# Local attention: 32-row score tiles in compact form, small products dealt out between large ones, two buffers of normed rows, global products in score banks

## The chip, the cores and the metric

The kernel runs as one program on one core of a Trainium2 chip. The metric is device time in microseconds, the median of several executions. The engines are named as the profile names them: PE is TensorE's matmul, PEld its weight load, DVE is VectorE, ACT is ScalarE, POOL is GpSimd, SP is SyncE, which here only issues transfers. TensorE's clock is granted at one of two levels, 1.2 or 2.4 GHz; a profile gives it as a share (PEclk 0.50 or 1.00, and a mean of these over a stretch).

## The reference, cut to what matters

Eight sublayers run one after the other on x, 8 batches of 512 rows of 256 floats. Each norms its input rows, computes, norms its output and adds it to x. The change touches the first sublayer alone, an attention with 16 heads of 16 columns, in which row 0 of each batch looks at all rows (the global query), and rows 1 + 128 j to 64 + 128 j for j = 0 to 3 look at themselves (four windows of 64 rows); the rows between the windows get zeros.

```python
q, k, v = (hidden @ Wq + bq), (hidden @ Wk + bk), (hidden @ Wv + bv)    # (b, 512, 16 heads, 16)
gp   = softmax(einsum('bghd,bshd->bhgs', q[:, :1], k) * scale)          # row 0 against all rows
gctx = einsum('bhgs,bshd->bghd', gp, v)
ap   = softmax(einsum('bwqhd,bwkhd->bwhqk', qw, kw) * scale)            # 4 windows of 64 rows
ctx  = einsum('bwhqk,bwkhd->bwqhd', ap, vw)
out  = concatenate([gctx, local]) @ Wo + bo
```

## The kernel before, in words

`windowed_attention` (L217) gives each engine one instruction stream, which runs a body once per batch (`each_batch`, L60: a loop over seven batches and the last one written out); semaphores join the engines. x stays on the chip. All products are float32, and each is issued as two TensorE instructions (a transpose as one), so that "x8" in a row of the timeline is four products.

Per batch, in PE's order (L536 on): the global query's scores against all keys (L541, 16 x 512), score tiles 0 and 1 (L512), the transposes of tile 0 (L519), tile 2, the transposes of the global softmax (L549), its product with the normed rows (L556), the context of tile 0 (L531), tile 1's transposes, tile 3, the global context through Wv (L565), context 1. Then, within the same body, the next batch begins: its normed rows are transposed (L130), and queries (L483), keys (L492) and values (L503) are projected, between the rest of this batch's transposes and contexts. At the end the context is transposed (L589) and goes through Wo (L596), and PE waits until DVE has added the bias to both halves of the result (L364, `o_ready`) before the next body starts.

A score tile n is a pair of windows (wp) and one chunk of 128 channels (c), that is 8 heads. For each window the 64 keys are spread by POOL to 8 x 64 columns, each head's columns zero outside of its 16 channels (`spread_keys`, L390, factor `head8`); TensorE multiplies 128 channels of 64 queries by these 512 columns. DVE takes the maximum of each row and head and subtracts it (L297, L302), ACT takes the exponential (L415), DVE sums it (L307), PE transposes it four times 128 x 128 (L519), ACT copies that from PSUM (L419), and 16 products of 64 x 64 by 64 x 16 make the context (L531), which DVE scales by the reciprocal sums (L355).

PSUM: `psA` (two banks) serves the transposed rows, all projections, all global products, the transposed context and the output; `psS`, `psP` and `psX` have two banks each for scores, turned scores and context. There is one buffer of normed rows, `xn` (written by L118), and the global product L556 reads it, so that statistics and norm of batch i + 1 stand on DVE behind L556 of batch i (L330).

Of the kernel before, what the change touches and what calls it, by code (L numbers as in the profile page):

```python
# [11 lines left out]
P = 128  # L12
NB = 8
# [203 lines left out]
def windowed_attention(nc, g, tag, w):  # L217
# [5 lines left out]
    with ExitStack() as ctx:  # L223
        s = Common(nc, ctx, g.sems)
        a, z = NormIn(g, s, tag), NormOut(g, s, tag)
        xnT, psA = a.xnT, a.psT
        qT = s.sb(tag + "qT", [P, EC, NW, WIN + 1])
        kT = s.sb(tag + "kT", [P, EC, T])
        v_win = s.sb(tag + "v_win", [P, NW, E])
        keys = s.sb(tag + "keys", [P, 2, 2, 8 * WIN])  # L230
        sc = s.sb(tag + "sc", [P, 2, 8 * WIN])
        mx = s.sb(tag + "mx", [P, 4, 8])
        sums = s.sb(tag + "sums", [P, 4, 8])
        rinv = s.sb(tag + "rinv", [P, 4, 8])
# [10 lines left out]
        gpr = s.sb(tag + "gpr", [H0, T])  # L245
# [3 lines left out]
        gctx = s.sb(tag + "gctx", [P, EC])  # L249
        psS = [s.ps(tag + f"psS{j}") for j in range(2)]  # L250
        psP = [s.ps(tag + f"psP{j}") for j in range(2)]
        psX = [s.ps(tag + f"psX{j}") for j in range(2)]
        const = s.sem(tag + "const")
        proj_psum = s.sem(tag + "proj_psum")
        proj_ready = s.sem(tag + "proj_ready")
# [11 lines left out]
        keys_ready = s.sem(tag + "keys_ready")  # L267
# [4 lines left out]
        sum_ready = s.sem(tag + "sum_ready")  # L272
# [17 lines left out]

        @block.vector
        def _(eng):
            ve = nc.vector

            def subtract_max(i, n):
                eng.wait_ge(s_psum, i * 4 + n + 1)
                ve.tensor_reduce(mx[:, n, :], heads(psS[n % 2][:, :]), AX.X, ALU.max).then_inc(max_ready, 1)  # L297
                eng.wait_ge(max_ready, i * 4 + n + 1)
                if n >= 2:
                    eng.wait_ge(prT_psum, i * 4 + n - 1)  # L300
                    eng.wait_ge(sum_ready, i * 4 + n - 1)
                ve.tensor_tensor(heads(sc[:, n % 2, :]), heads(psS[n % 2][:, :]), spread(mx[:, n, :], WIN),  # L302
                                 ALU.subtract).then_inc(sub_ready, 1)

            def row_sums(i, n):
                eng.wait_ge(exp_ready, i * 4 + n + 1)
                ve.tensor_reduce(sums[:, n, :], heads(sc[:, n % 2, :]), AX.X, ALU.add).then_inc(sum_ready, 1)  # L307

            def first_query(n):
                for c in range(EC):  # L310
                    eng.wait_ge(proj_ready, n * 6 + c + 1)
# [3 lines left out]
            def body(i, more):  # L315
                eng.wait_ge(g_psum, i + 1)
                ve.tensor_reduce(gmx[:, :], psA[0][0:H0, :], AX.X, ALU.max).then_inc(g_max, 1)
                eng.wait_ge(g_max, i * 2 + 1)
                ve.tensor_scalar(gneg[:, :], gmx[:, :], -SCALE0, None, ALU.mult).then_inc(g_max, 1)
                subtract_max(i, 0)  # L320
                subtract_max(i, 1)
                eng.wait_ge(g_exp, i + 1)
                ve.reciprocal(ginv[:, :], gsum[:, :]).then_inc(g_norm, 1)
                eng.wait_ge(g_norm, i * 2 + 1)
                ve.tensor_scalar(gpr[:, :], gexp[:, :], ginv[:, 0:1], None, ALU.mult).then_inc(g_norm, 1)
                row_sums(i, 0)
                subtract_max(i, 2)
                row_sums(i, 1)
                if more:
                    eng.wait_ge(gx_psum, i + 1)  # L330
                    a.statistics(eng, i + 1)
                subtract_max(i, 3)
                if more:
                    a.normalise(eng, i + 1)
                row_sums(i, 2)

                eng.wait_ge(gc_psum, i + 1)
                ve.tensor_tensor(gdiag[:, :, :], psA[1][:, 0:EC * H0].rearrange("p (c h) -> p c h", c=EC),
# [6 lines left out]
                row_sums(i, 3)  # L345
                eng.wait_ge(sum_ready, i * 4 + 4)
                ve.reciprocal(rinv[:, :, :], sums[:, :, :]).then_inc(inv_ready, 1)
                eng.wait_ge(inv_ready, i + 1)
                eng.wait_ge(x_psum, i + 1)
                for b in range(2):  # L350

                    out = ctxs[:, :, :].rearrange("p a (m b d) -> p a m b d", b=2, d=D0)[:, :, :, b, :]
                    inv = rinv[:, :, :].rearrange("p (a c) (m b) -> p a c m b", a=2, b=2)[:, :, :, :, b]
                    for wp in range(WPAIRS):
                        ins = ve.tensor_tensor(  # L355
                            out[:, wp, :, :].rearrange("p (c m) d -> p c m d", c=EC),
                            psX[b][:, wp * P:(wp + 1) * P].rearrange("p (c m d) -> p c m d", c=EC, d=D0),
                            inv[:, wp, :, :].unsqueeze(3).to_broadcast([P, EC, 4, D0]), ALU.mult)
                    ins.then_inc(ctx_ready, 1)
                if more:  # L360
                    first_query(i + 1)
                for j in range(2):
                    eng.wait_ge(o_psum, i * 2 + j + 1)
                    ve.tensor_tensor(o[:, 2 * j:2 * j + 2, :], psA[j][:, :], w["bo"][:, :], ALU.add).then_inc(o_ready, 1)  # L364
                eng.wait_ge(o_ready, i * 2 + 2)
                z.vector(eng, i, lambda t: o[:, t, :], o_psum, 2)
# [3 lines left out]
            eng.wait_ge(const, 2)  # L370
            a.vector(eng, 0, first=True)
            eng.wait_ge(g.weights[w["sem"]], w["count"])
            first_query(0)
            each_batch(eng, body)

# [4 lines left out]
        @block.gpsimd  # L380
        def _(eng):
            def spread_keys(i, n):
                wp, c = divmod(n, 2)
                eng.wait_ge(proj_ready, i * 6 + 3 + c)
                if n >= 2:
                    eng.wait_ge(s_psum, i * 4 + n - 1)
                for k in range(2):
                    at = (2 * wp + k) * P + 1
                    kw = kT[:, c, at:at + WIN].unsqueeze(1).to_broadcast([P, 8, WIN])
                    nc.gpsimd.tensor_tensor(heads(keys[:, n % 2, k, :]), kw, spread(w["head8"][:, :], WIN),  # L390
                                            ALU.mult).then_inc(keys_ready, 1)

            def body(i, more):
                spread_keys(i, 2)
                spread_keys(i, 3)
                if more:
                    a.gpsimd(eng, i + 1)
                    eng.wait_ge(s_psum, i * 4 + 4)
                    spread_keys(i + 1, 0)
                    spread_keys(i + 1, 1)  # L400
                z.gpsimd(eng, i)
            eng.wait_ge(g.weights[w["sem"]], w["count"])
            z.gpsimd_start(eng)
            a.gpsimd(eng, 0)
            spread_keys(0, 0)
            spread_keys(0, 1)
            each_batch(eng, body)

        @block.scalar
        def _(eng):  # L410
            sc_e = nc.scalar

            def exponent(i, n):
                eng.wait_ge(sub_ready, i * 4 + n + 1)
                sc_e.activation(sc[:, n % 2, :], sc[:, n % 2, :], ACT.Exp, scale=SCALE0).then_inc(exp_ready, 1)  # L415

            def turned(i, n):
                eng.wait_ge(prT_psum, i * 4 + n + 1)
                sc_e.copy(prT[:, n % 2, :], psP[n % 2][:, :]).then_inc(prT_ready, 1)  # L419

            def queries(n):
                for c in range(EC):
                    eng.wait_ge(proj_psum, n * 6 + c + 1)
                    sc_e.activation(qT[:, c, :, :].rearrange("p w n -> p (w n)"), psA[c][:, 0:NW * (WIN + 1)],
                                    ACT.Identity, bias=w["bq"][:, c:c + 1]).then_inc(proj_ready, 1)

            def all_keys(n):
                for c in range(EC):
                    eng.wait_ge(proj_psum, n * 6 + c + 3)
                    sc_e.activation(kT[:, c, :], psA[c][:, :], ACT.Identity,  # L430
                                    bias=w["bk"][:, c:c + 1]).then_inc(proj_ready, 1)

            def values(n):
                for j in range(2):
                    eng.wait_ge(proj_psum, n * 6 + j + 5)
                    sc_e.copy(v_win[:, 2 * j:2 * j + 2, :], psA[j][:, :]).then_inc(proj_ready, 1)

            def body(i, more):
                eng.wait_ge(g_max, i * 2 + 2)
                sc_e.activation(gexp[:, :], psA[0][0:H0, :], ACT.Exp, scale=SCALE0, bias=gneg[:, 0:1],  # L440
# [11 lines left out]
                if more:  # L452
                    a.scalar(eng, i + 1)
                turned(i, 2)
                if more:
                    queries(i + 1)
# [2266 lines left out]
```

## Time and profile before

| | us |
|---|---|
| median of 3 runs | 2650.29 (2648.68 to 2650.48) |
| the profiled execution | 2644.04 |
| its span, first to last instruction | 2642.3 |

Over the span PE is busy 84%, DVE 67%, ACT 40%, POOL 39%, and the mean granted clock is 0.92. The first sublayer runs from the start to about 382 us. In the timeline a row has start, length, engine, line, operation, tiles and count, and in brackets how long the engine sat idle before it and what ended that. The length of a group includes the time in which its last product drains; the next group can start before that, and the distance from start to start is the pace. Names drop buffer numbers and the sublayer's prefix (`l_psT` is `psA`).

### The profile page before, as it was taken

The numbers are of one execution on the slowest core, as the hardware profiler recorded it, in microseconds if no ns is written. First come the engines' busy times: TensorE is split into PE (matmuls) and PEld (weight loads), VectorE is DVE, ScalarE is ACT, GpSimd is POOL, SyncE is SP. The second block draws the span as 40 slices with busy tenths as digits, with TensorE's granted clock in tenths as the row PEclk, the third lists the DMA queues.
The fourth block names the chain that finished last, engine by engine and source line by source line (L and its number), as shares of the span: only waits on it lengthen the run. The fifth ranks groups of instructions, "written<-read, shape, count | busy, mean of one in ns | idle before, by whom it ended". The sixth has DMA issues, their size and how long they took to land. (4 is left out here: it accounts for less than half of the span.)

```text
span 2642.3 us, 53351 instructions
## 1 busy us (share of the span) xinstructions
PE 2217.4 (84%) x19906; PEld 1485.1 (56%) x19906; DVE 1766.8 (67%) x3796; ACT 1051.0 (40%) x1631; POOL 1024.4 (39%) x909
## 2 busy tenths in 40 slices
PE   6787858868888898888787999977899899989995
PEld 3454537755555565556553554545566666656663
DVE  2544456757877887777676878777745655444887
ACT  2222226634343433342445676664433333323332
POOL 2323222225454664556241223232445666551111
PEclk8888878978998999989898999998989999999998
DMA  3000010000000000000000000001000000000000
GB/s 121 0 0 0 0 48 0 0 12 2 3 2 2 2 3 2 2 2 3 20 1 12 1 0 0 0 1 36 4 29 0 0 0 0 0 1 0 24 16 24
DMA packets 21591, 24.71 MB, mean 9 GB/s; under 512 B 3648, under 2 KB 20032, under 8 KB 21184
## 3 DMA queue, kind: packets, MB, share of 16 engines
q1 hardware_dynamic: 21440, 22.50, 2.7%
q8 instruction: 119, 1.95, 0.3%
q14 instruction: 32, 0.26, 0.0%
HBM read 18.30 MB, written 4.19 MB: 9 GB/s over the span
## 5 line engine op out<-in xcount | busy, mean ns | idle before, releaser
L191 POOL TENSOR_TENSOR l_out_rs<-l_out_ve,minus_half 128x4 f32<-128x4 f32 x64 | 70.5, 1102 | 616.2 <-DVE l_out_ve L176 616.2
L1864 DVE TENSOR_SCALAR l_wts<-l_psS,l_k_norm 128x384 f32<-128x384 f32 (+3 forms) x512 | 242.8, 543 | 69.4 <-PE l_psS L2114 69.0
L1391 PE MATMUL l_psT<-l_xnT,arena 128*128 128x512 f32 x512 | 252.6, 645 | 2.2 <-ACT l_dA L1340 2.2
L123 POOL TENSOR_TENSOR l_in_rs<-l_in_ve,minus_half 128x4 f32<-128x4 f32 x64 | 72.8, 1138 | 300.1 <-DVE l_in_ve L110 300.1
L2357 POOL TENSOR_TENSOR l_kv_lo<-l_kv,l_kv_hi 128x1024 fp32r<-128x1024 f32 x64 | 151.8, 2382 | 51.3 <-ACT l_kv_hi L2397 51.3
L1391 PEld LDWEIGHTS l_psT<-l_xnT,arena 128*128 128x128 f32 x512 | 102.0, 207 | 121.6 <-issue 109.9
L2003 ACT ACTIVATE l_wts<-l_wts,l_decay 128x1280 f32<-128x1280 f32 x128 | 166.2, 1359 | 6.8 <-DVE l_wts L1864 6.7
L171 DVE BATCH_NORM_STATS2 l_out_st<-l_o 128x6 f32<-128x256 f32 x192 | 69.5, 414 | 136.4 <-ACT l_o L2401 105.4
L198 POOL TENSOR_TENSOR x<-x,l_out_y 128x256 f32 (+1 forms) x192 | 143.8, 778 | 23.9 <-DVE l_out_y L182 23.9
L1928 POOL TENSOR_SCALAR_AFFINE_SELECT l_wts<-l_wts 128x512 f32<-128x512 f32 (+1 forms) x96 | 72.9, 789 | 184.4 <-ACT l_wts L2003 184.4
L130 PE MATMUL l_psT<-ident,l_xn 128*128 128x128 f32 x384 | 63.8, 321 | 93.1 <-DVE l_xn L118 73.5
L2397 ACT CAST l_kv_hi<-l_kv 128x1024 fp32r<-128x1024 f32 x64 | 67.0, 1047 | 181.9 <-DVE l_kv L2292 180.7
L118 DVE TENSOR_SCALAR l_xn<-x,l_in_mv,l_in_rs 128x256 f32 (+1 forms) x256 | 112.4, 501 | 38.6 <-POOL l_in_rs L123 38.0
L1444 PEld LDWEIGHTS l_psL<-l_Ct,l_Bt 64*64 64x64 f32 x6144 | 101.9, 136 | 49.6 <-issue 45.2
L1444 PE MATMUL l_psL<-l_Ct,l_Bt 64*64 64x32 f32 x6144 | 110.2, 221 | 17.3 <-POOL l_Bt L1264 5.9
L1264 POOL TENSOR_TENSOR l_Bt<-l_Bt,l_tot 128x512 f32<-128x512 f32 x80 | 114.2, 1446 | 18.4 <-PE l_psL L1444 18.0
L933 PE MATMUL l_psH<-l_xnT,arena 128*128 128x512 f32 x256 | 120.2, 602 | 1.2 <-ACT l_xnT L137 1.2
L941 PE MATMUL l_psO<-arena,l_h 128*128 128x256 f32 x512 | 118.3, 379 | 0.0
L2111 PE MATMUL l_psS<-l_q,l_kz 32*128 32x512 f32 (+3 forms) x1024 | 96.7, 469 | 24.0 <-DVE l_wts L1864 24.0
L2486 PE MATMUL l_psC<-arena,l_headsT 128*128 128x256 f32 x512 | 114.5, 379 | 0.0
L941 PEld LDWEIGHTS l_psO<-arena,l_h 128*128 128x128 f32 x512 | 96.5, 190 | 30.6 <-issue 19.8
L130 PEld LDWEIGHTS l_psT<-ident,l_xn 128*128 128x128 f32 x384 | 54.3, 167 | 103.8 <-issue 67.4
(292 smaller groups left out, 5520.1 us busy)
## 6 DMA issues: line engine op xcount, KB each, us to landing
x<-x_dram SPq DMA_DIRECT2D x8, 512.0 KB, 7.3
arena<-l_W_dram SPq DMA_DIRECT2D x4, 1024.0 KB, 8.4
out_dram<-x SPq DMA_DIRECT2D x8, 512.0 KB, 2.9
arena<-l_W_in_dram SPq DMA_DIRECT2D x1, 2056.0 KB, 8.1
arena<-l_W_V_dram SPq DMA_DIRECT2D x1, 1024.0 KB, 5.2
arena<-l_W_O_dram SPq DMA_DIRECT2D x1, 1024.0 KB, 7.6
arena<-l_Wq_dram SPq DMA_DIRECT2D x2, 256.0 KB, 3.6
arena<-l_Wk_dram SPq DMA_DIRECT2D x2, 256.0 KB, 3.9
```

Source lines behind the costliest of these rows:

```text
L118: ve.tensor_scalar(self.xn[:, t:t + 1, :], self.x_tile(n, t), self.mv[:, t, 0:1], self.rs[:, t:t + 1], ALU.subtract, ALU.mult).then_inc(se ...
L130: last = self.nc.tensor.transpose(self.psT[c][:, t * P:(t + 1) * P], self.xn[:, t, c * P:(c + 1) * P], self.g.ident[:, :])
L198: self.nc.gpsimd.tensor_tensor(xt, xt, self.y[:, t:t + 1, :], ALU.add).then_inc(self.added, 1)
L933: mm = nc.tensor.matmul(psH[f % HB][:, :], W1[:, c, f * P:(f + 1) * P], xnT[:, c, 1:T + 1], start=c == 0, stop=c == EC - 1)
L941: mm = nc.tensor.matmul(half_bank(t), h[:, f, t * P:(t + 1) * P], W2[:, f, :], start=f == 0 and t % 2 == 0, stop=f == FT - 1, skip_group_c ...
L1264: gp.tensor_tensor(b, b, t[:, :, :, 1:2].to_broadcast([P, 2, T // (2 * m), m]), ALU.mult).then_inc(b_ready, 1)
L1391: mm = te.matmul(ps[:, :], w["W_in"][:, c, cols:cols + P], xnT[:, c, 1:T + 1], start=c == 0, stop=c == EC - 1)
L1444: mm = te.matmul(psL[2 * k + b][hf * DS:(hf + 1) * DS, at:at + 32], Bt[r, p, t:t + DS], late, start=True, stop=True, skip_group_check=True)
L1864: ins = ve.tensor_scalar(wts[:, f, 4 * par + k, cols(t)], psS[n % RING][:, T_COL[t][0] - first:T_COL[t][0] - first + T_COL[t][1]], k_norm[ ...
L2003: sc.activation(v, v, ACT.Exp, scale=decay[:, h:h + 1]).then_inc(exp_ready, 1)
L2357: nc.gpsimd.tensor_tensor(kv_lo[t % 3][:, half, :, :], kv[n % 2][:, :, :], kv_hi[t % 3][:, half, :, :].bitcast(F32), ALU.subtract).then_in ...
L2486: mm = nc.tensor.matmul(psC[t][:, 0:E], headsT[:, t % 2, k, :], W_O[:, k, :], start=k == 0, stop=k == 7)
```

## The change

**Scores.** A score tile u is now 32 channels (two heads) of both chunks, for all four windows. The key operand is `kz[par]`, the projected keys with the channels of the other head of the pair set to zero (scale by `pairs`, bias by `bkz`), written by ACT out of PSUM with two more instructions per chunk. A product is 32 channels of 64 queries by 64 keys; 32 of them fill a pair of tiles, in `psS[0]` and `psS[1]`. POOL's `spread_keys` is gone.

**Sums.** The values get a 17th column of ones per head pair (`v_win`, `D0 + 1`), so the context's product gives the sum of the exponentials; the four DVE sums (L307) are gone. Values of a head pair's first and second head go to different halves of the partitions, so that each product of the value projection has 128 columns in place of 256.

**Order.** The output product of batch i - 1 and its norm move into body i, between score tiles; the batch ends with the transposed context. Statistics of batch i + 1 stand first on DVE, the norm writes the other one of two buffers of normed rows, and the bodies are written out in pairs. Global products use the score banks once these are read, and the normalisation of the global softmax is folded into a 16 x 16 scaled identity (`gscale`).

PE's order in a body becomes: scores of tiles 0 and 1, the global query's scores (L541 of before), first half of the output of batch i - 1, turn 0, scores of tiles 2 and 3, second half of the output, turn 1, the next batch's normed rows, contexts 0 and 1, queries 0, the turned global softmax (L549), turn 2, queries 1, its product with the normed rows (L556), turn 3, context 2, keys 0, the global context (L565), context 3, keys 1, values, the transposed context (L589).

**Banks.** `psA` and `psP` become four banks, `bank[0..3]`, given out by purpose.

```diff
+        G1_BANK, O_BANK, P_BANK, T_BANK, Q_BANK, K_BANK, V_BANK, CT_BANK = 2, (0, 1), (3, 2, 2, 3), (0, 3), (1, 0), (1, 2), 0, 3
+        psG2, psG3, psG4 = psS[0][:, 0:TT * H0], psS[1][:, 0:EC * H0], psS[0][:, 0:EC * H0]
...
         @block.vector
+            def body(i, par, before, more):
+                if more:
+                    a.statistics(eng, i + 1)
+                subtract_max(i, 0)
+                subtract_max(i, 1)
+                eng.wait_ge(g_psum, i + 1)
+                ve.tensor_reduce(gmx[:, :], bank[G1_BANK][0:H0, :], AX.X, ALU.max).then_inc(g_max, 1)
...
+                if before:
+                    z.free(eng, i - 1)
+                    add_bias(i - 1, 0)
+                if more:
+                    normalise(i + 1, 1 - par)
+                subtract_max(i, 2)
+                if before:
+                    add_bias(i - 1, 1)
+                eng.wait_ge(g_exp, i + 1)
+                ve.reciprocal(ginv[:, :], gsum[:, :]).then_inc(g_norm, 1)
...
+                ve.tensor_scalar(gscale[:, :], g.ident[0:H0, 0:H0], ginv[:, 0:1], None, ALU.mult).then_inc(g_norm, 1)
+                subtract_max(i, 3)
+                if before:
+                    eng.wait_ge(o_ready, i * 2)
+                    z.statistics(eng, i - 1, source, o_ready, 0)
+                if more:
+                    first_query(i + 1)
+                if before:
+                    z.normalise(eng, i - 1, source)
+                global_context(i)
+                contexts(i)
...
         @block.scalar
+            def all_keys(n):
+                for c in range(EC):
+                    eng.wait_ge(k_psum, n * EC + c + 1)
+                    ps = bank[K_BANK[c]]
+                    for par in range(2):
+                        sc_e.activation(kz[par][:, c, :, :], windows(ps[:, :])[:, :, 1:WIN + 1], ACT.Identity,
+                                        scale=w["pairs"][:, par:par + 1], bias=bkz[:, par, c:c + 1])
...
         @block.tensor
+            def scores(i, pair):
+                wait_apart(g, eng, k_ready, i * EC + EC)
+                if pair:
+                    wait_apart(g, eng, sub_ready, i * 4 + 2)
+                for wp in range(WPAIRS):
+                    for c in range(EC):
+                        for par in range(2):
+                            at = ((wp * 2 + c) * 2 + par) * WIN
+                            for u in (2 * pair, 2 * pair + 1):
+                                r = slice(32 * u, 32 * u + 32)
+                                for k in range(2):
+                                    mm = te.matmul(psS[u % 2][k * WIN:(k + 1) * WIN, at:at + WIN],
+                                                   qT[r, c, 2 * wp + k, 1:WIN + 1], kz[par][r, c, 2 * wp + k, :],
+                                                   start=True, stop=True, skip_group_check=True)
                 mm.then_inc(s_psum, 1)
...
+            def body(i, par, before, more):
...
+                scores(i, 0)
...
+                if before:
+                    output(i - 1, 0)
+                turn(i, 0)
+                scores(i, 1)
+                if before:
+                    output(i - 1, 1)
+                eng.wait_ge(g_exp, i + 1)
+                turn(i, 1)
+                if more:
...
+                    turn_rows(i + 1, 1 - par)
...
+                context(i, 0)
+                context(i, 1)
+                if more:
...
+                    queries(i + 1, 0)
...
+                turn(i, 2)
+                if more:
+                    queries(i + 1, 1)
...
+                turn(i, 3)
+                context(i, 2)
+                if more:
...
+                    all_keys(i + 1, 0)
...
+                context(i, 3).then_inc(x_psum, 1)
                 if more:
+                    all_keys(i + 1, 1)
...
+                    values(i + 1)
                 eng.wait_ge(ctx_ready, i * 2 + 2)
...
```

## Rows read from the trace of the kernel before

**Rows 1.** Windows view: span, busy PE, PEld, DVE, ACT, POOL (instructions), PEclk, DMA, GB/s

```profile
297.10:341.20 44.10, 35.06 (x273) 21.80 (x274) 21.17 (x54) 11.24 (x22) 13.18 (x14) 0.85 0.00 0
```

**Rows 2.** Timeline of PE, batch 5 and the start of batch 6

```profile
254.58 1.94 PE L512 MATMUL l_psS<-l_keys,l_qT 128*64 128x512 f32 x8
260.34 1.11 PE L519 MATMUL l_psP<-ident,l_sc 128*128 128x128 f32 x4 [3.82 <-ACT l_sc L415]
261.38 1.98 PE L512 MATMUL l_psS<-l_keys,l_qT 128*64 128x512 f32 x4
...
264.86 1.96 PE L556 MATMUL l_psT<-l_gprT,l_xn 128*128 128x16 f32 x16 [0.30 <-ACT l_gprT L446]
...
267.43 1.11 PE L519 MATMUL l_psP<-ident,l_sc 128*128 128x128 f32 x4
...
270.38 1.15 PE L565 MATMUL l_psT<-l_gx,arena 128*128 128x16 f32 x8
...
274.03 1.97 PE L130 MATMUL l_psT<-ident,l_xn 128*128 128x128 f32 x8 [1.92 <-DVE l_gdiag L338]
275.78 1.06 PE L519 MATMUL l_psP<-ident,l_sc 128*128 128x128 f32 x4
277.16 2.12 PE L483 MATMUL l_psT<-l_xnT,arena 128*128 128x260 f32 x8 [0.31 <-ACT l_xnT L137]
279.21 0.66 PE L531 MATMUL l_psX<-l_v_win,l_prT 64*64 64x16 f32 x32
279.80 0.66 PE L519 MATMUL l_psP<-ident,l_sc 128*128 128x128 f32 x4
280.29 3.60 PE L492 MATMUL l_psT<-l_xnT,arena 128*128 128x512 f32 x8
...
284.40 3.67 PE L503 MATMUL l_psT<-arena,l_xnT 128*64 128x256 f32 x32
...
290.43 5.40 PE L596 MATMUL l_psT<-arena,l_ctxT 128*128 128x256 f32 x16 [1.01 <-ACT l_ctxT L463]
297.12 1.89 PE L541 MATMUL l_psT<-l_kT,l_q 128*16 128x512 f32 x4 [1.28 <-DVE l_o L364]
298.93 1.51 PE L512 MATMUL l_psS<-l_keys,l_qT 128*64 128x512 f32 x6
```

**Rows 3.** Windows view, columns as in rows 1, three stretches of batch 5

```profile
270.60:274.00 3.40, 1.51 (x40) 1.38 (x40) 3.33 (x9) 0.63 (x1) 0.00 (x0) 1.00 0.00 0
274.00:277.40 3.40, 3.06 (x13) 2.67 (x14) 1.23 (x4) 1.37 (x3) 0.00 (x0) 0.50 0.00 0
277.40:281.00 3.60, 3.60 (x46) 2.72 (x47) 0.00 (x0) 1.66 (x4) 0.00 (x0) 1.00 0.00 0
```

**Rows 4.** Timeline of PE in the third sublayer, transposes and small products

```profile
731.86 1.09 PE L1401 MATMUL l_psT<-ident,l_xn 128*128 128x128 f32 x8 [0.77 <-ACT l_xt L1356]
...
764.34 1.16 PE L1481 MATMUL l_psY<-l_SD,l_xt 64*64 64x64 f32 x64
...
770.01 1.85 PE L1497 MATMUL l_psY<-l_Ct,l_h 64*64 64x64 f32 x56
```

**Rows 5.** Lines view of 0 to 382 us: busy us, mean ns, idle before

```profile
L390 POOL TENSOR_TENSOR l_keys<-l_kT,arena 128x512 f32<-128x512 f32 x64 | 66.6, 1071 | 108.7 <-ACT l_kT L430 104.4 <-PE l_psS L512 4.3
L307 DVE TENSOR_REDUCE l_sums<-l_sc 128x8 f32<-128x512 f32 x32 | 21.6, 675 | 0.0
L463 ACT ACTIVATE l_ctxT<-l_psT,arena 128x256 f32<-128x256 f32 x16 | 6.7, 473 | 8.7 <-PE l_psT L589 8.7
```

**Rows 6.** Timeline, first batch on PE, and the last context and last add of the sublayer

```profile
30.99 3.67 PE L503 MATMUL l_psT<-arena,l_xnT 128*64 128x256 f32 x32
70.74 3.72 PE L596 MATMUL l_psT<-arena,l_ctxT 128*128 128x256 f32 x16 [1.01 <-ACT l_ctxT L463]
...
364.60 1.05 PE L531 MATMUL l_psX<-l_v_win,l_prT 64*64 64x16 f32 x32 [0.77 <-ACT l_prT L419]
...
378.86 2.96 POOL L198 TENSOR_TENSOR x<-x,l_out_y 128x256 f32<-128x256 f32 x4 [0.53 <-DVE l_out_y L182]
```

More of the change, by code:

```diff
@@ L313, in first_query, with add_bias @@
                                      ALU.mult).then_inc(q0_ready, 1)
[L315 to L335, printed above, removed]
+            def add_bias(i, j):
+                eng.wait_ge(o_psum, i * 2 + j + 1)
+                ve.tensor_tensor(o[:, 2 * j:2 * j + 2, :], bank[O_BANK[j]][:, :], w["bo"][:, :],
+                                 ALU.add).then_inc(o_ready, 1)
@@ L373, in _ @@
             first_query(0)
-            each_batch(eng, body)
+            body(0, 0, False, True)
+            with eng.Fori(0, NB // 2 - 1) as m:
+                body(m * 2 + 1, 1, True, True)
+                body(m * 2 + 2, 0, True, True)
+            body(NB - 1, 1, True, False)
+            z.free(eng, NB - 1)
+            add_bias(NB - 1, 0)
+            add_bias(NB - 1, 1)
+            eng.wait_ge(o_ready, NB * 2)
+            z.vector(eng, NB - 1, source, o_ready, 0)
         @block.sync
@@ L381, in _, with body @@
         def _(eng):
[L382 to L395, printed above, removed]
+            def body(i, before, more):
                 if more:
                     a.gpsimd(eng, i + 1)
[L398 to L402, printed above, removed]
+                if before:
+                    z.invert(eng, i - 1)
+                    z.add(eng, i - 1, 0, TT)
             z.gpsimd_start(eng)
             a.gpsimd(eng, 0)
-            spread_keys(0, 0)
-            spread_keys(0, 1)
-            each_batch(eng, body)
+            body(0, False, True)
+            with eng.Fori(1, NB - 1) as i:
+                body(i, True, True)
+            body(NB - 1, True, False)
+            z.gpsimd(eng, NB - 1)
         @block.scalar
@@ L411, in _, with exponent @@
             sc_e = nc.scalar
[L413 to L421, printed above, removed]
+            def exponent(i, u):
+                eng.wait_ge(sub_ready, i * 4 + u + 1)
+                sc_e.activation(sc[:, u % 2, :], sc[:, u % 2, :], ACT.Exp, scale=SCALE0).then_inc(exp_ready, 1)
@@ L508, in scores @@
-            def scores(i, n):
-                wp, c = divmod(n, 2)
-                eng.wait_ge(keys_ready, i * 8 + 2 * n + 2)
-                for k in range(2):
-                    mm = te.matmul(psS[n % 2][k * WIN:(k + 1) * WIN, :], qT[:, c, 2 * wp + k, 1:WIN + 1],
-                                   keys[:, n % 2, k, :], start=True, stop=True, skip_group_check=True)
+                        mm = te.transpose(bank[T_BANK[c]][:, t * P:(t + 1) * P], xn[buf][:, t, c * P:(c + 1) * P],
+                                          g.ident[:, :])
@@ new lines, in output @@
+            def output(i, j):
+                eng.wait_ge(ctxT_ready, i * EC + EC)
+                eng.wait_ge(gc_steps, i * 3 + 3)
+                for t in range(2 * j, 2 * j + 2):
+                    for c in range(EC):
+                        mm = te.matmul(bank[O_BANK[j]][:, (t % 2) * E:(t % 2 + 1) * E],
+                                       ctxT[:, c, t * P:(t + 1) * P], w["Wo"][:, c, :],
+                                       start=c == 0, stop=c == EC - 1)
+                mm.then_inc(o_psum, 1)
```

321 lines of the change are left out of this document (169 added, 152 removed).

## Prediction

> **What bounds the kernel now.** I read three views. The windows view of one batch first [rows 1]: of 44.10 us PE is busy 35.06, DVE 21.17, ACT 11.24, POOL 13.18, and the granted clock is 0.85. No other engine is near its limit, so the sublayer lasts as long as PE's order, made of work, waits and half clock. The timeline of PE [rows 2] shows how the three hang together: the first L512 of two batches stand at 254.58 and 298.93, a period of 44.35. In it PE waits 3.82 for the first exponential, 1.92 until DVE has freed a bank, 1.01 and 1.28 at both ends of the output product. Then the clock [rows 3]: between 270.60 and 274.00 PE ran L565 and L531, products with 16 columns, and sat idle, busy 1.51 of 3.40; the next stretch is at 0.50, the 1.2 GHz level. Being busy isn't enough either: L556 and an L531 ran nearly without a gap from 264.86, and the four transposes at 267.43 last 1.11, where those at 279.80 last 0.66 [rows 2]. So what costs clock is a stretch of waits or of products with few columns. The price of one half-clock stretch is read from the output: 5.40 at 290.43 against 3.72 in the first batch [rows 2, 6], 1.7 us.
>
> **The change part by part.** All sums are against the profiled execution, 2644.04 (span 2642.3); the median of the runs is 6.25 above it.
>
> PE's work per batch at full clock, from start-to-start distances where I have them: global scores 1.81 (297.12 to 298.93); queries 2.05 (277.16 to 279.21); a context 0.59, a turn of four transposes 0.49 (279.21, 279.80, 280.29); keys 3.60; L556 1.96; L565 1.15 [rows 2]; output 3.72 [rows 6]; eight transposes of rows 1.09 [rows 4]. The turned global softmax isn't shown at a clean level; it has eight instructions like L565, 1.15. The transposed context is four transposes, 0.49.
>
> Two are new in shape. Scores: before, two tiles took 1.94 in eight long instructions [rows 2]; now 64 instructions with 32 x 64 weights and 64 columns. The trace has no such tile. Nearest is L1481, 64 x 64, 64 columns, whose order also goes through two row halves and two column halves: 64 in 1.16. L1497 uses row and column half together, so two places in turn: 56 in 1.85, or 2.11 for 64. The far bound is products one behind the other, L565's 1.15 / 8 = 0.144 each, 9.2 per pair of tiles. I take 1.16, since the order agrees with L1481's [rows 4], and keep 2.11 and 9.2 for the rivals. Values: still 32 instructions, half as many columns; between 1.83 (half of 3.67) and 3.67 [rows 2]; I take 2.0, since the columns set it.
>
> Sum: scores 2.32, global scores 1.81, output 3.72, turns 1.96, rows 1.09, contexts 2.36, queries 2.05, global 1.15 + 1.96 + 1.15, keys 3.60, values 2.0, transposed context 0.49: 25.7 us. Against the same sum of before, the values save 1.7 and the scores 1.6 (four tiles took 2 x 1.94). The rest of the gain is waits and clock.
>
> The waits, one by one. Between scores 0 and turn 0 lie now the global scores and half the output, 1.81 + 1.86 = 3.7, against the 3.82 that PE waited there; scores 2 and 3 wait for both subtractions of the pair (new, since `psS` is read until then; queued behind it are the second output half and turn 1), but turn 0 comes first. The transposes of rows no longer wait for DVE to free a bank, since norm and statistics stand an earlier place and write the other buffer. Queries still wait for ACT's copy of the transposed rows; two contexts (1.18) cover it as one turn (1.06, half clock) did, and I keep its 0.31 [rows 2]. The transposed context waits for DVE's scaling, hidden behind keys 1 and values, 1.80 + 2.0. The output's 1.01 and 1.28 go, since score products and turns lie between. New waits for banks (`gc_steps`, `o_ready`, `sub_ready` before L549 and L556, `q_ready`) each ask for a step that ended at least a group earlier; if that cover failed, all that follows on PE would move. I price them at nothing and the cover's loss in the third rival. With the 0.31 a batch is 26.0 at full clock.
>
> The other engines. DVE loses the four row sums, 4 x 0.675 [rows 5], and gets small scalings: under 20 us [rows 1] in 29. ACT gets four `kz` instructions of 128 x 256, 0.473 each by the same shape [rows 5]: 13.1, and they stand behind keys 0 and keys 1, before PE's next scores; values and the transposed context (2.5) cover the last three (0.47 + 0.47 + about 0.7). POOL loses eight spreads of 1.07 [rows 5], 8.6 of its 13.18; its queue keeps the adds of batch i - 1 ahead of the reciprocal root for batch i + 2, 2.96 [rows 6], which isn't needed until a third of the next batch. SP's queue isn't touched. DVE's statistics, moved to the front, wait for all of x once, in batch 0. So nothing but PE can set the period.
>
> The clock. Of the places that went to half clock, the two waits and the idle ends of the output are gone. Two thin places remain: transposed context, small scores and global scores in a row; and L556, turn 3, context 2. I charge each with one half-clock stretch: 3.4. Period 29.4.
>
> One rule speaks against this. The trace shows transposes lifting the clock: from 274.00 to 277.40 PE ran L130 and L519 and hardly anything else, at 0.50, and after that it was at 1.00 [rows 2, 3]. The Trainium skill, TensorE: Matmul & The Clock Gate, Part 4: PE-mode transpose, says that transposes don't count as PE activity for the clock. By that rule turn 1, rows and contexts 0 and 1 would be a third thin place; the trace doesn't agree with it, and it is a rival below. The skill's TensorEngine Tiling (Array Packing), Key Properties, says that a change of the tiling drains the engine. Rows 2 don't show a drain: L519 starts 0.59 after an L531 that lasts 0.66. With 0.07 for each of some 24 changes the sum would be 10 us more.
>
> The ends. Batch 0: values start on PE at 30.99 [rows 6]; plus 2.0 and 0.3 for the wait on two new small constants, the body starts at 33.3. It has no output (- 3.7) to cover the subtractions; of the 3.82 that cover hid I take 2.0 as open, and one half-clock stretch: 26.0. Six batches: 176.4. Last batch: no rows, queries, keys, values (- 8.7), the context's last product at 26.0 - 8.7 + 1.4 with one stretch of half clock, less the transposed context, lands at 18.7; from there the chain is as before, from the end of L531 (365.65) to the last add (381.82), 16.2 [rows 6]: 34.9. End of the sublayer: 33.3 + 26.0 + 176.4 + 34.9 = 270.6 in place of 381.8, 111.2 less. Later sublayers wait for nothing of the first but x. 2650.3 - 111.2 = **2539**.
>
> **The rivals.**
> - *Full clock throughout.* The thin places are short and have large products on both sides: 6 x 3.4 + 2 x 1.7 = 23.8 less, 2515. Chance 0.12.
> - *Transposes don't hold the clock.* One more stretch of 1.7 in eight batches: 2553. Rows 3 speak against it. 0.05.
> - *Waits come back.* ACT or DVE, each in strict order with steps of three batches mixed, is late with one step and PE waits 3.82 and 1.92 again, each with a stretch of half clock: 9.1 in six batches, half that in two: 2603. Their shares of the period speak against it. 0.08. All saved waits reappearing gives no change; 0.03.
> - *Small scores go two at a time.* 0.95 more per pair, and one more thin stretch: 3.6 in eight batches, 2568. 0.10.
> - *Slower: the clock stays at 1.2 GHz for the whole sublayer*, since products are small nearly everywhere. Column-bound work doubles (as a turn does, 0.49 to about 1.05), load-bound work (L549, L556, L565) doesn't: 21.4 x 2 + 4.3 + 0.3 = 47.4. Against 44.35 that is 3.0 in six batches, about 4 at the ends: 2672. It decides from the point where 26.0 + 21.4 s = 44.35, some 86% of the work at half clock. Keys, values, output and queries, 11.4 of 25.7, are large products and speak against it. 0.04. *Slower, scores one behind the other*: 8 more per pair of tiles, 16 in eight batches, 2668; 0.03, since L1481 overlaps.
>
> **How the numbers follow.** The forecast has 0.55. A measurement of this kernel tells about 0.2% (5 us) from no change. Faster: 0.55 + 0.12 + 0.05 + 0.08 + 0.10 = 0.90; same 0.03; slower 0.07. For 8 in 10 the range must hold the forecast (26 to 32 us a batch), full clock, the rule on transposes and the slower scores, 0.82: 2505 to 2580; the low end adds values at their lower bound and no open wait in batch 0.
>
> **What would show it.** Right: the period of L541's like near 29, PE busy above 95% of it, first sublayer over at about 271, 64 score instructions in about 1.2, granted clock near 0.9 with its low places after the transposed context and after L556, no wait of PE over 1 us but in the first and last batch. Wrong: score products 30 ns apart or more; PE waiting on ACT before queries or turn 2; a clock of 0.5 through keys and output. A later sublayer that changes by more than a few us would be outside of all this.

## The result and the profile after

The changed kernel takes 2542.5 us, median of four runs (2541.09 to 2544.2), beside 2649.57 for the kernel before on the same chip: ratio 0.9596, 95% interval 0.958 to 0.9613. The forecast was 2539, so the time is 3.5 us off. The trace says that this is luck: the first sublayer gained 24 us more than forecast, and the third, whose code isn't touched, lost 34.

The profiled execution took 2543.3, its span 2541.6. From the page of after: the span, and the granted clock in 40 slices.

```profile
span 2541.6 us, 54954 instructions
...
PEclk9997897888988888898989999979799999999998
```

The sublayers are told apart by the memset of POOL at the start of each. The windows view, with the columns of rows 1, gives the first and the third. Before:

```profile
13.80:382.10 368.30, 282.99 (x2176) 176.43 (x2176) 171.03 (x434) 91.24 (x177) 105.65 (x113) 0.84 0.04 12
568.30:1272.10 703.80, 601.87 (x10304) 397.59 (x10304) 517.36 (x926) 259.70 (x425) 367.93 (x274) 0.90 0.01 3
```

After:

```profile
13.70:246.80 233.10, 213.89 (x3072) 161.09 (x3072) 134.85 (x397) 97.88 (x202) 39.52 (x50) 0.93 0.06 19
433.50:1171.60 738.10, 624.00 (x10304) 411.57 (x10304) 513.64 (x926) 259.50 (x425) 367.29 (x275) 0.87 0.01 3
```

368.3 became 233.1, 135.2 less where 111.2 was forecast. The third went from 703.8 to 738.1 with the same 10304 products: PE busy 22.1 more at a lower clock, and idle 12.2 more (738.1 - 624.0 = 114.1, where it was 101.9). The six others moved by less than 0.6.

Three batches of the first sublayer in the windows view (the second, the fifth, the last), and the timeline of PE for the second, which answers to rows 2:

```profile
58.04:82.75 24.71, 24.71 (x386) 18.77 (x385) 16.64 (x49) 12.05 (x26) 4.91 (x6) 1.00 0.01 2
132.17:158.58 26.41, 26.41 (x386) 19.37 (x385) 16.72 (x49) 12.06 (x26) 4.90 (x6) 0.94 0.00 0
209.70:246.75 37.05, 27.18 (x345) 22.09 (x344) 18.71 (x49) 7.50 (x17) 7.97 (x10) 0.70 0.01 2
```

```profile
58.04 1.16 PE L557 MATMUL l_psS<-l_kz,l_qT 32*64 32x64 f32 x64
59.13 1.89 PE L600 MATMUL l_psR<-l_kT,l_q 128*16 128x512 f32 x4
60.95 1.99 PE L589 MATMUL l_psT<-arena,l_ctxT 128*128 128x256 f32 x8
62.78 0.60 PE L565 MATMUL l_psR<-ident,l_sc 128*128 128x128 f32 x4
...
69.83 1.06 PE L627 MATMUL l_psS<-l_gscale,l_gexp 16*128 16x16 f32 x8
...
72.20 1.85 PE L637 MATMUL l_psS<-l_gprT,l_xn_odd 128*128 128x16 f32 x16
73.90 0.64 PE L565 MATMUL l_psR<-ident,l_sc 128*128 128x128 f32 x4
74.46 0.66 PE L579 MATMUL l_psX<-l_v_win,l_prT 64*64 64x17 f32 x32
75.05 1.99 PE L531 MATMUL l_psT<-l_xnT,arena 128*128 128x512 f32 x4
...
78.35 1.99 PE L531 MATMUL l_psR<-l_xnT,arena 128*128 128x512 f32 x4
80.27 1.97 PE L541 MATMUL l_psT<-arena,l_xnT 128*64 128x128 f32 x32
82.16 0.66 PE L659 MATMUL l_psR<-ident,l_ctxs 128*128 128x128 f32 x4
```

PE is busy for the whole period, with no bracketed wait in any row. 64 score products last 1.16, as read off L1481 [rows 4]; values 1.97, from 3.67. The clock is at its upper level for all of this batch. In the fifth it is at 0.5 for one stretch, from 149.2:

```profile
149.20:152.60 3.40, 3.40 (x9) 1.34 (x6) 0.22 (x1) 0.09 (x1) 1.48 (x3) 0.53 0.00 0
```

That is the second thin place of the prediction (L637, turn 3, context 2, at 146.3 to 149.2): behind it lies a half-clock stretch in two of the six middle batches (here and at 200.6), with 26.4 for a period. The first thin place (L659, scores, global scores) costs none in any middle batch.

### The profile page after: what moved, and what is told of

It is laid out like the page before. It is cut to its first block and busy times, and to the rows that moved or that the text cites. A ratio compares the mean times of both kernels' runs of the same rounds, so it can differ in the third digit from the quotient of the medians.

```text
span 2541.6 us, 54954 instructions
## 1 busy us (share of the span) xinstructions
PE 2171.1 (85%) x20802; PEld 1484.4 (58%) x20802; DVE 1726.6 (68%) x3759; ACT 1057.4 (42%) x1655; POOL 957.6 (38%) x845
## 5 line engine op out<-in xcount | busy, mean ns | idle before, releaser
L1464 PE MATMUL l_psT<-l_xnT,arena 128*128 128x512 f32 x512 | 265.4, 672 | 2.2 <-ACT l_dA L1413 2.2
L1517 PEld LDWEIGHTS l_psL<-l_Ct,l_Bt 64*64 64x64 f32 x6144 | 108.4, 145 | 62.7 <-issue 58.3
L1517 PE MATMUL l_psL<-l_Ct,l_Bt 64*64 64x32 f32 x6144 | 116.3, 229 | 30.7 <-issue 18.2
L118 DVE TENSOR_SCALAR l_xn<-x,l_in_mv,l_in_rs 128x256 f32 (+1 forms) x224 | 101.4, 515 | 37.4 <-POOL l_in_rs L123 36.8
L2559 PEld LDWEIGHTS l_psC<-arena,l_headsT 128*128 128x128 f32 x512 | 95.4, 190 | 11.9
L130 PE MATMUL l_psT<-ident,l_xn 128*128 128x128 f32 x320 | 48.1, 300 | 62.1 <-DVE l_xn L118 54.9
```

The lines of the kernel that those rows point to most:

```text
L118: ve.tensor_scalar(self.xn[:, t:t + 1, :], self.x_tile(n, t), self.mv[:, t, 0:1], self.rs[:, t:t + 1], ALU.subtract, ALU.mult).then_inc(se ...
L1464: mm = te.matmul(ps[:, :], w["W_in"][:, c, cols:cols + P], xnT[:, c, 1:T + 1], start=c == 0, stop=c == EC - 1)
L1517: mm = te.matmul(psL[2 * k + b][hf * DS:(hf + 1) * DS, at:at + 32], Bt[r, p, t:t + DS], late, start=True, stop=True, skip_group_check=True)
L2559: mm = nc.tensor.matmul(psC[t][:, 0:E], headsT[:, t % 2, k, :], W_O[:, k, :], start=k == 0, stop=k == 7)
```

## The third sublayer, which nobody touched

Its time moved, its code didn't. The timeline of PE at the top of a pass of its loop, after (L1517), then before (the same line, L1444):

```profile
661.17 3.58 PE L1517 MATMUL l_psL<-l_Ct,l_Bt 64*64 64x32 f32 x128 [2.84 <-issue]
664.67 3.74 PE L1464 MATMUL l_psT<-l_xnT,arena 128*128 128x512 f32 x4
```

```profile
787.40 2.09 PE L1444 MATMUL l_psL<-l_Ct,l_Bt 64*64 64x32 f32 x122
790.00 0.31 PE L1444 MATMUL l_psL<-l_Ct,l_Bt 64*64 64x32 f32 x6 [0.52 <-issue]
790.24 3.70 PE L1391 MATMUL l_psT<-l_xnT,arena 128*128 128x512 f32 x8
```

After, PE stands 2.3 to 3.2 us at the top of six passes, waiting for no semaphore ("issue"), and runs at half clock behind it (3.58 for the 128 products). Before, the wait is 0.5 to 1.2, lies between the 122nd and 123rd product, and the clock stays up. The queue q8, which brings instructions, has packets all through this sublayer, 16 KB each, and none in the second and third pass of the first sublayer's loop (107.5 to 209). Its line in the DMA view of the third sublayer, before, then after:

```profile
q8 instruction: 93, 1.52, 1.0%
```

```profile
q8 instruction: 99, 1.62, 0.9%
```

That is six more, as many as the loop's jumps back. A packet is 256 instructions of 64 bytes. The compiled program of PE grew from 12108 to 14146 instructions, and the loop of the third sublayer, 2694 long, now begins at place 3818 in place of 1780: 234 instead of 244 behind a multiple of 256. The theory: what PE pays at the jump back hangs on where the loop lies among the 16 KB pieces.

The Trainium skill, Runtime: NRT & Kernel Launch, Instruction fetch mechanics, says that PE keeps 2048 instructions, refilled in 16 KiB blocks, and that crossing a block is mostly hidden; for a taken branch whose target isn't in the window held, it says that the target's page has to be fetched before execution goes on. The packets of 16 KB agree, and so does the size as far as it was tried: in e7 below a loop that grows from about 1600 instructions to over 2100 begins to be fetched. The wait of after, at the very top of a pass, agrees with the sentence on the branch. That a crossing is hidden doesn't hold in a pass of this loop: the wait of before and of e1 and e2 below lies at a block's end.

## Experiments

Medians of before beside these runs were 2647.51 to 2648.51. A shift is waits on a semaphore that has long had its value, added to PE's program to move what follows. From e4 on the variants carry a shift that puts the third sublayer's loop where e1 has it (245 or 246), so that they are compared with e1. Their third sublayers take 706.0 to 709.4 where e1's takes 703.7, so what a variant costs is read from the length of its first sublayer.

**e1: 11 instructions more**, at the end of PE's program of the first sublayer.

```
+            for _ in range(20):
+                eng.wait_ge(const, 5)
```

> The kernel after with 20 waits for an event long past appended to PE's stream at the end of the first sublayer, where PE is idle for over 9 us; they compile to 11 instructions, so that all later PE code, the third sublayer's loop among it, lies 11 instructions further on. Between the kernels before and after, that loop took 34.3 us longer (703.8 to 738.1) with no change in its code, with PE idle 2.3 to 3.2 us at the top of each pass. Theory A (place of the loop in PE's instruction stream): the loop's top lies again at the same place within a block of 256 instructions as in the kernel before; the idle time falls to 0.5 to 1.2, the third sublayer takes 704, the whole 2508 to 2512. Theory B (the shorter first sublayer shifts at which moment the clock is looked at, and the loop has locked into a worse rhythm): 11 instructions in idle time change nothing lasting, third sublayer 738, whole 2542.

It takes 2505.86 (2504.14 to 2506.85), ratio 0.9465 [0.9449, 0.948]. Third sublayer 703.7, clock as before. Windows of the first and the third sublayer and timeline of e1:

```profile
13.90:244.00 230.10, 210.89 (x3072) 159.06 (x3072) 134.94 (x397) 97.86 (x202) 39.52 (x50) 0.94 0.06 19
430.70:1134.40 703.70, 602.13 (x10304) 397.50 (x10304) 517.05 (x926) 259.73 (x425) 368.17 (x275) 0.91 0.01 3
```

```profile
649.84 2.03 PE L1519 MATMUL l_psL<-l_Ct,l_Bt 64*64 64x32 f32 x121
653.06 0.32 PE L1519 MATMUL l_psL<-l_Ct,l_Bt 64*64 64x32 f32 x7 [1.19 <-issue]
```

The 34 us are back, which theory B has no room for, and this version beats after by 36.6 and before by 142.

**e2: 129 instructions more**, the same edit with 256 waits; the loop begins at 107.

> As the last, with 256 waits, 129 instructions. The top of the third sublayer's loop lies some 130 instructions ahead of a block's end. Theory A: PE gets through some 130 instructions, about half of the first 128 products, then waits 1.2 to 2.2 us per pass; third sublayer between 704 and 738, near 715 to 725. Theory B: 738, or any value that does not go with the wait in the first products of a pass.

It takes 2543.85 (two runs), ratio 0.961 [0.9591, 0.9629], third sublayer 742.4: a miss. Two waits a pass now, 1.6 to 1.9 and 1.1. The first:

```profile
662.14 1.98 PE L1519 MATMUL l_psL<-l_Ct,l_Bt 64*64 64x32 f32 x65 [1.62 <-issue]
```

The wait lies where a piece ends: 149 instructions behind the top, 63 products are done and 65 are left (two instructions to a product and some 24 ahead of them). In before and e1 it is the second end, at 268 and 267 (122 and 121 products), in after the first, at 22. So theory A was right on the place of the wait and wrong on its price.

**e3: the kernel before with 246 instructions more**, so that its loop begins at 234, as after's.

```
             each_batch(eng, body)
+            for _ in range(492):
+                eng.wait_ge(const, 2)
```

> The kernel before with 492 waits (246 instructions) at the end of PE's stream of the first sublayer, where PE is idle for 11 us: the third sublayer's loop is moved to the place within a block where the kernel after has it. The first sublayer's work is that of the kernel before. Theory A: the third sublayer takes 738 as in the kernel after, the whole 2650 + 34 = 2684 (up to 2690 if the waits outlast the idle time). Theory B: 704 and 2650.

It takes 2696.86, ratio 1.0185 [1.0168, 1.0202]; third sublayer 743.8, 40 more, with waits of 2.7 to 2.95 at the top of its passes:

```profile
583.00:1326.80 743.80, 628.54 (x10304) 413.48 (x10304) 511.29 (x927) 259.89 (x425) 367.31 (x275) 0.86 0.01 3
```

(The first sublayer got 16.5 longer too, since the added waits outlasted PE's idle time at its end.) The loss has nothing to do with attention: the loop's place alone makes it.

**e4: the small products in one clump.** On PE, queries and keys 0 go behind context 3; ACT and DVE follow.

```
                 context(i, 3).then_inc(x_psum, 1)
                 if more:
+                    queries(i + 1, 0)
+                    queries(i + 1, 1)
+                    all_keys(i + 1, 0)
                     all_keys(i + 1, 1)
```

> The kernel after, shifted by 11 instructions as the first of these, with the small products no longer dealt out: both query projections and keys 0 stand behind context 3, so that contexts 0 and 1, the global products, turns 2 and 3 and contexts 2 and 3 follow each other without a large product between them; ACT's and DVE's steps are put in the same order. Work is the same. Theory of the prediction (thin stretches cost clock, large products between them keep it): the clock falls to 0.5 in about each batch, and PE waits for exponentials and copies that the projections covered; period 24.7 plus 1.7 to 3.4 of half clock plus 1 to 3 of waits, 27.5 to 31; the whole 20 to 45 us over the shifted kernel. Rival (the order is worth nothing, the gain came from less work and from the output's place): period within 0.5 of 24.7, whole within 5 us of the shifted kernel.

It takes 2528.24 (2524.92 to 2529.25), 22 over e1; first sublayer 246.6 where e1 has 230.1. Windows of the sublayer, and PE where its clock falls:

```profile
13.30:259.90 246.60, 227.46 (x3072) 174.81 (x3072) 135.56 (x397) 99.19 (x201) 39.47 (x49) 0.87 0.06 19
```

```profile
98.34 1.86 PE L629 MATMUL l_psS<-l_gprT,l_xn 128*128 128x16 f32 x16
100.05 0.89 PE L563 MATMUL l_psR<-ident,l_sc 128*128 128x128 f32 x4
100.86 1.05 PE L577 MATMUL l_psX<-l_v_win,l_prT 64*64 64x17 f32 x32
101.85 1.89 PE L637 MATMUL l_psS<-l_gx,arena 128*128 128x16 f32 x8
103.66 1.05 PE L577 MATMUL l_psX<-l_v_win,l_prT 64*64 64x17 f32 x32
104.65 3.83 PE L523 MATMUL l_psT<-l_xnT,arena 128*128 128x260 f32 x8
```

The same products, without the waits that the expectation counted with, and in every batch the clock falls in the stretch that now holds transposes and narrow products alone (94.4 to 104.6). Dealing the small products out between the large ones is worth 16.5 us, all of it clock: PE's idle time is 19 us in both.

**e5: output product and its norm in their own batch**, on PE behind the transposed context, on DVE and POOL at the end of the body.

```
-                if before:
-                    output(i - 1, 0)
...
+                output(i, 0)
+                output(i, 1)
```

> The kernel after, PE's later code placed as in the first shifted kernel (12 instructions on), with the output product of a batch and its norm put back to the end of its own body: nothing but the global scores then lies between scores 0 and turn 0, and turn 0 and scores 2 and 3 follow at once. Theory of the prediction (the output is what covers the subtractions and exponentials): PE waits some 0.5 before turn 0, 0.7 before scores 2, 0.8 before turn 1, 1.1 for the transposed context, about 3 to 4 in all, and the thin stretch from the transposed context through turn 1 costs one or two half-clock stretches of 1.7: period 24.7 + 5 to 7 = 30 to 32, first sublayer 35 to 50 us longer than the 230 of the shifted kernel, whole 2540 to 2556. Rival (bound by work alone, other steps fill in): period under 26, whole under 2515.

It takes 2592.48 (2583.9 to 2602.73), 87 over e1, far over the expectation. Timeline of PE, then of DVE in the same batch:

```profile
112.54 1.08 PE L551 MATMUL l_psR<-ident,l_sc 128*128 128x128 f32 x4 [7.00 <-ACT l_sc L423]
```

```profile
106.41 2.20 DVE L182 TENSOR_SCALAR l_out_y<-l_o,l_out_mv,l_out_rs 128x256 f32<-128x256 f32 x4 [1.12 <-POOL l_out_rs L191]
108.53 1.39 DVE L105 BATCH_NORM_STATS2 l_in_st<-x 128x6 f32 x4
...
110.32 0.68 DVE L309 TENSOR_REDUCE l_mx<-l_psS 128x8 f32<-128x512 f32 x1
```

The scores were there at 103.7, but DVE came to their maximum at 110.3: bias, norm of the output and statistics stood ahead of it. Two things changed in this run, PE's order and that of DVE and POOL; e8 parts them.

**e8: PE as in e5, DVE and POOL as in e1.**

> The shifted version of after, with the output product at the end of its own batch on PE as in the previous run, but with DVE's and POOL's order left as in the shifted version: the bias add and the norm of the output stay in the next batch, behind the first two subtractions. Same output. In the previous run PE waited 7.0 us in each batch for the first exponential, and DVE came to the first row maximum only after bias, norm of the output and statistics. Theory A, DVE's queue: with DVE's order back, the first exponential ends 3.3 us after the start of the scores, as in the shifted version (104.70 to 107.98), so PE waits some 0.4 us behind the global scores and still 1.1 us for the copy of the transposed context; with one half-clock stretch of 1.7 that is 2 to 3.5 a batch, first sublayer 245 to 258 us, median 2518 to 2535. Theory B, PE's cover: it is the 3.7 us of output product between scores and turns that hide the chain; without it PE waits about 1.9 and 1.9 us for the two exponentials and 1.1 for the copy, with two half-clock stretches, 8 a batch: first sublayer near 294, median near 2570. Theory C, the place of the output itself: as the previous run, 2592.

It takes 2537.89 (2522.8 to 2542.3), ratio 0.957 [0.9529, 0.9611]; first sublayer 258.3, at the upper end of theory A, the median 3 above it. Windows of the first sublayer in e5, the same in e8, and one batch of e8:

```profile
13.60:329.40 315.80, 241.90 (x3072) 185.18 (x3072) 136.48 (x397) 97.69 (x201) 39.40 (x49) 0.82 0.04 15
```

```profile
13.60:271.90 258.30, 222.61 (x3072) 167.67 (x3072) 134.19 (x397) 97.37 (x201) 39.67 (x49) 0.91 0.05 18
87.33:119.71 32.38, 29.92 (x386) 22.31 (x385) 16.57 (x49) 12.04 (x25) 4.92 (x6) 0.84 0.00 1
```

All of PE's waits in the timeline of that batch:

```profile
90.79 0.63 PE L565 MATMUL l_psR<-ident,l_sc 128*128 128x128 f32 x4 [0.47 <-ACT l_sc L437]
...
93.16 0.66 PE L565 MATMUL l_psR<-ident,l_sc 128*128 128x128 f32 x4 [0.55 <-ACT l_gexp L473]
...
96.03 1.14 PE L525 MATMUL l_psT<-l_xnT,arena 128*128 128x260 f32 x4 [0.29 <-DVE l_o L324]
...
116.06 3.72 PE L589 MATMUL l_psT<-arena,l_ctxT 128*128 128x256 f32 x16 [1.11 <-ACT l_ctxT L495]
```

The wait of 7.0 came from the order of DVE, with POOL's beside it: 57 us (315.8 to 258.3), 38 of them idle time of PE. PE's place of the output is worth 28 (258.3 against 230.1): 16.5 of idle time (35.7 against 19.2) and 11.7 of busy time at a lower clock (0.91 against 0.94). As cover for the first exponential it was needed for 0.5 us, not for the 1.9 of theory B.

**e6: the four row sums kept on DVE**, computed and not used.

> The first shifted kernel (11 instructions) with the four row sums put back on DVE (0.675 each, 2.7 per batch), their result unused. Theory (PE alone sets the period; DVE was busy 0.67 of the period, 16.5 of 24.7, and has 8 us free): no change, whole within 4 us of 2506. Rival (DVE's strict order is late with one step that PE needs, since the sums stand ahead of the norm of the next batch and of the output's norm): up to 2.7 per batch, 8 x 2.7 = 22 us, whole up to 2528.

It takes 2508.18, ratio 0.9471 [0.9445, 0.9497], as e1. DVE is busy 152.8 of 226.6 in the first sublayer (134.9 of 230.1 in e1): work off the path, worth nothing, though it was 21.6 us of DVE in the kernel before [rows 5]. (That its first sublayer is 3.5 shorter than e1's is clock, 0.96 against 0.94: in the middle batches one half-clock stretch where e1 has two, and a shorter one in the last batch.)

**e7: each score product twice.**

```
-                                for k in range(2):
+                                for k in (0, 1, 0, 1):
```

> The kernel after, later PE code placed as in the first shifted kernel, with every score product issued twice: 128 more instructions of 32 x 64 per batch, result unchanged. Theory (PE bound without slack, small products at 1.09 per 64): 2 x 1.09 = 2.2 per batch, and as thin work it may bring a half-clock stretch in some batches; first sublayer 17 to 25 us longer than 230, whole 2523 to 2531. Rival (slack on PE): less than 8 us.

It takes 2538.75, 33 over e1 (28 in the first sublayer), where the products alone should give 17 to 25. A period without disturbance is 26.67 (58.55 to 85.22), 1.97 more for 128 products, 15 ns each, 16 us in eight batches. Most of the rest is the jump back again, 7.9 us of waits behind two jumps and half clock behind these: the loop of the first sublayer grew by 512 instructions, from about 1600 to over 2100, and is now fetched on every pass. The instruction queue from 58.5 to 207 us, and PE at the top of a pass:

```profile
q8 instruction: 24, 0.39, 1.1%
```

```profile
114.50 0.91 PE L557 MATMUL l_psS<-l_kz,l_qT 32*64 32x64 f32 x45 [2.54 <-issue]
117.04 2.61 PE L557 MATMUL l_psS<-l_kz,l_qT 32*64 32x64 f32 x83 [1.62 <-issue]
```

**e9: score products of one place in a row.** 16 on the same 32 rows and the same half of the columns, then the next place, in place of a round through four places: the loops over `u` and `k` stand outside those over `wp`, `c` and `par`.

```
+                for u in (2 * pair, 2 * pair + 1):
+                    for k in range(2):
...
-                            for u in (2 * pair, 2 * pair + 1):
-                                for k in range(2):
```

> The shifted version of after with the 64 score products of a pair in another order: 16 in a row at the same place of the array (the same 32 rows and the same half of the columns), then the next place, in place of a round through the four places. Same products, same banks, same output. Theory A, the products are paced by their issue, 17 ns each, wherever they stand: 1.16 us for 64, median as the shifted version, 2503 to 2509. Theory B, they overlap only from place to place: one behind the other at 0.144 us would be 9.2 a pair, 8 more in 16 pairs, 2634; two at a time, as 2.11 a pair, 2521. The bound of 9.2 in the prediction rests on B, and the choice of 1.16 on the order through the places.

It takes 2559.35 (2555.74 to 2561.11), ratio 0.9661 [0.9639, 0.9684]; between the two prices of theory B.

```profile
96.52 3.40 PE L557 MATMUL l_psS<-l_kz,l_qT 32*64 32x64 f32 x64
99.85 3.49 PE L600 MATMUL l_psR<-l_kT,l_q 128*16 128x512 f32 x4
```

64 products last 3.40 in place of 1.16, 52 ns from one to the next in place of 17. So they overlap from place to place, and the order is worth 2.24 in 16 pairs, 36 us; behind them the global scores run at half clock (3.49 for 1.89). Together the first sublayer is 50 longer than e1's.

## Why the prediction was right, and where it wasn't

**Step by step, first sublayer.** Start of batch 0: 34.1 (33.3 forecast). Batch 0: 23.9 (26.0). Six middle batches: 151.6 (176.4). Last: 37.1 (34.9). End 246.8 where 270.6 was forecast; the middle batches are all of the miss, some 17 of it clock, 6 work and 2 the wait kept for queries.

- *Work:* right. 25.7 forecast, 24.7 measured. Scores 1.09 from start to start (1.16), output 2 x 1.83 (3.72), values 1.89 (2.0), keys with their successor 3.75 (3.60). The mis-sized term is the three small global products, 3.58 for 4.26: two of their prices were lengths, which include the drain (L637 lasts 1.85, and the next group starts 1.70 after it), one of these from a row that begins in a half-clock stretch [rows 2, L565], and the third was taken by likeness.
- *Waits:* right. PE waits nowhere in a middle batch, not even the 0.31 kept for queries. But the reason given for the first exponential, 3.7 us of cover, is more than was needed: e8 shows 0.47 without the output, since DVE now comes to the maxima at once.
- *Other engines:* right in direction. The `kz` instructions last 0.56, not 0.473, and PE waits for ACT in no middle batch; e6 shows that the row sums were worth nothing.
- *Clock:* the step that failed. Two thin places were charged 1.7 each in every batch, 12 stretches in the six middle ones. Measured: two. With the waits gone the rival "full clock throughout" (period 26.0) was nearly the truth; 24.7 and, twice, 26.4. The rows for the charge [rows 3] were of a batch with waits, and it was carried to one without. That such a charge is real shows in e4, where the same products in a clump pay it in every batch.
- *Last batch:* 2.2 too short (and its 1.4 should have been 1.2, 1.7 less 0.49). It was charged one half-clock stretch; the trace has 17 us on end, from 221.1 to 238.1, which holds L637 and, behind two idle times, the output, 6.28 in place of 3.7. Ahead of it, from 217.9, lie transposes and narrow products alone:

```profile
221.51 3.43 PE L637 MATMUL l_psS<-l_gprT,l_xn_odd 128*128 128x16 f32 x16
...
232.92 6.28 PE L589 MATMUL l_psT<-arena,l_ctxT 128*128 128x256 f32 x16 [0.98 <-issue]
```

Of the 135.2 us gained, 66.1 is idle time of PE (85.3 to 19.2). Of the 69.1 of busy time, the half clock gives at most 42: by the windows rows it holds for 2 x 0.16 x 368.3 = 118 us before and 2 x 0.07 x 233.1 = 33 after, and a stretch costs half its length. The rest, 27 or more, is less work; the 3.3 per batch of the prediction make 26.

**The later sublayers.** "Later sublayers wait for nothing of the first but x" is true of semaphores and was the wrong question. PE's program got 2038 instructions longer, and that moved a loop that is fetched anew on each pass; the prediction had no term for it, and named a change in a later sublayer as outside of all it covers. This cost 34.3 us and hid the 23.8 that the first sublayer did better: 2539 - 23.8 + 34.3 = 2549.5 where the profiled execution, put on the median's footing (6.25 above it, as the prediction did), gives 2543.3 + 6.25 = 2549.6. The median of after itself stands 0.8 below its profiled execution in place of 6.25 above, and that brings it back to 2542.5. So the number was hit by errors that cancel; e1 shows what the change is worth without the move: 2505.86, at the low end of the range and nearer to the rival's 2515 than to the forecast.

**The rivals.** "Scores one behind the other" and "two at a time" fell by the 1.16; e9 shows the first as a real price of another order, 3.40 rather than 9.2. "Transposes don't hold the clock": in no middle batch of after did the clock fall behind turn 1, rows and contexts. What the Trainium skill, TensorE: Matmul & The Clock Gate, Part 4: PE-mode transpose, says of transposes isn't refuted by this, since large products lie near; in e4 a stretch made of transposes and narrow products does lose the clock, and which of the two does it stays open. "1.2 GHz for the whole sublayer" rested on load-bound products that don't double at half clock. They nearly do: L637 lasts 3.43 above and 1.85 at full clock, so that this rival was priced some 4 us a batch too low. "Waits come back" came true nowhere in after, and in e5 it shows what it would have cost with DVE's and POOL's order changed.

**Left open.** Why a piece's end 12 instructions behind the loop's top (before) costs nothing there, while the next one at 268 does, and one 22 behind the top (after) costs 2.3 to 3.2. One mark of the costly places is on record: the third sublayers of after, e2 and e3 have 99 packets in q8, those of before, e1 and e4 to e9 have 93. Whether the packet is the cause was not tried. And why in after the second thin place loses the clock in two of six like batches.

## What to carry to other kernels

Where a wait is worth more than work, look first at the order of the engine that releases it: the order of DVE and POOL cost 57 us in e5, PE's place of the cover 28. Spread narrow products between wide ones, and step through the places of the array from one small product to the next. After an edit that changes an engine's instruction count, compare the untouched stages too: a long loop can lose tens of microseconds by where it lies, and a few padding instructions give them back.

## What the runs showed of the hardware

- A loop of 2694 PE instructions is fetched on every pass in 16 KB packets (93 or 99 of them in the third sublayer, by its place), one of about 1600 isn't (no packet from 107.5 to 209 us), one of over 2100 is (e7). The wait at the jump is 0.5 to 3.2 us by its place, and behind the longer waits the half clock costs more than the wait: of 34.3 us, 12.2 were idle.
- Products of 32 x 64 weights and 64 columns follow each other every 17 ns when the four places take turns, every 52 ns at one place.
